# Cross-attention with six key tiles of 112, keys projected as differences that add up in the score banks

## The diff under test

The 154 context rows are padded by 6 rows to 672 keys, in six tiles of 112 where there were six of 128, the first overlapping the second by 96. Keys from the 225th on are projected from differences: column i of `kvD` is input i + 224 less input i. A score tile n of 2 or more adds its three passes to the scores of tile n - 2, which are still in its bank with the row's maximum taken off; the fourth pass is left to the first two tiles. The maxima are taken from the same keys: three products of 224 columns for each 128 queries, the second and third adding to the one two places earlier in its bank, so that there are 12 products and 12 reductions where there were 8. The products are spread between the passes, one after two passes and one after the third.

```diff
-MAIN = P + S
-KEYS = MAIN + RW
+PAD = 6
+C_LAT = PAD + CTX
+KEYS = C_LAT + S
-KT = 1 + MAIN // P
+KT = 6
+TW = KEYS // KT
+CHAINS = 2
+STEP = CHAINS * TW
+NSTEP = KT // CHAINS
+NM = QT * NSTEP
...
+    def max_place(n):
+
+        return CHAINS * (n // (CHAINS * NSTEP)) + n % CHAINS, n % (CHAINS * NSTEP) // CHAINS
...
-            nc.scalar.activation(kv_hi[:, b, :], kvT[:, b, :], ACT.Copy).then_inc(kv_high, 1)
+            for low, high, src in input_parts(b):
+                last = nc.scalar.activation(high, src, ACT.Copy)
+            last.then_inc(kv_high, 1)
...
+            nc.vector.tensor_tensor(kvD[:, b, :], kvT[:, b, STEP:], kvT[:, b, 0:KEYS - STEP], ALU.subtract).then_inc(kv_ready, 1)
...
-                dve.wait_ge(sm_done, u * 2 * QT + n + 1)
-                nc.vector.tensor_reduce(nm2[:, n // 2, n % 2, :], psX[n % 2][:, :].rearrange("p (h n) -> p h n", h=2)[:, :, 0:HALF],
+                t, c = max_place(n)
+
+                dve.wait_ge(sm_done, u * NM + n + 1)
+                nc.vector.tensor_reduce(nm3[:, t, :, c], psX[n % 2][:, :].rearrange("p (h n) -> p h n", h=2)[:, :, 0:STEP],
                                         AX.X, ALU.max, negate=True).then_inc(max_done, 1)
...
-            nc.vector.tensor_tensor(nmw[:, :, :, 0], nm2[:, :, 0, :], nm2[:, :, 1, :], ALU.min).then_inc(joined, 1)
+            nc.vector.tensor_reduce(nmw[:, :, :, 0], nm3[:, :, :, :], AX.X, ALU.min).then_inc(joined, 1)
...
         def max_scores(u, par, n):
-            t, a = divmod(n, 2)
+            t, c = max_place(n)
             for h in range(2):
                 r = slice(DH * h, DH * h + DH)
-                last = nc.tensor.matmul(psX[n % 2][:, 512 * h:512 * h + HALF], QH[par][r, P * t:P * t + P],
-                                        KH[par][r, HALF * a:HALF * a + HALF], start=True, stop=True)
+                last = nc.tensor.matmul(psX[n % 2][:, 512 * h:512 * h + STEP], QH[par][r, P * t:P * t + P],
+                                        KH[par][r, STEP * c:STEP * c + STEP], start=c == 0, stop=True,
+                                        skip_group_check=c > 0)
             last.then_inc(sm_done, 1)
...
-        def score_tile(u, par, n):
-            if n >= 2:
+        def score_passes(u, par, n, js):
+            if n >= 2 and js[0] == 0:
 
                 pe.wait_ge(exp_done, u * STU + n - 1)
-            cols = slice(KEY_AT[n], KEY_AT[n] + P)
-            parts = [(KH[par][:, cols], QH[par]), (KH[par][:, cols], QL[par]), (KL[par][:, cols], QH[par]), (KR[:, :], QR)]
-            for j, (k, q) in enumerate(parts):
+            cols = slice(TW * n, TW * n + TW)
+            parts = [(KH[par][:, cols], QH[par]), (KH[par][:, cols], QL[par]), (KL[par][:, cols], QH[par])]
+            if n < CHAINS:
+
+                parts.append((KR[:, 0:TW], QR))
+            for j in js:
+                k, q = parts[j]
                 for h in range(2):
                     r = slice(DH * h, DH * h + DH)
-                    last = nc.tensor.matmul(psS[n % 2][:, 512 * h:512 * h + S], k[r, :], q[r, :], start=j == 0,
-                                            stop=j == len(parts) - 1)
-            last.then_inc(st_done, 1)
+                    last = nc.tensor.matmul(psS[n % 2][0:TW, 512 * h:512 * h + S], k[r, :], q[r, :], start=n < CHAINS and j == 0,
+                                            stop=j == len(parts) - 1, skip_group_check=n >= CHAINS)
+            if js[-1] == len(parts) - 1:
+                last.then_inc(st_done, 1)
...
             score_tile(u, par, 0)
-
-            pe.wait_ge(v_out, u + 1)
-            score_tile(u, par, 1)
             if prev:
 
                 pe.wait_ge(on_done, u)
             max_scores(u + 1, other, 1)
-            score_tile(u, par, 2)
-            next_max(u + 1, other, (2, 3))
-            score_tile(u, par, 3)
-            next_max(u + 1, other, (4,))
-            score_tile(u, par, 4)
-            next_max(u + 1, other, (5,))
-            score_tile(u, par, 5)
-            next_max(u + 1, other, (6, 7))
+
+            pe.wait_ge(v_out, u + 1)
+            score_passes(u, par, 1, (0, 1))
+            next_max(u + 1, other, (2,))
+            score_passes(u, par, 1, (2, 3))
+            next_max(u + 1, other, (3,))
+            for n in range(2, KT):
+                score_passes(u, par, n, (0, 1))
+                next_max(u + 1, other, (2 * n,))
+                score_passes(u, par, n, (2,))
+                next_max(u + 1, other, (2 * n + 1,))
```

More of the change, by code:

```diff
@@ L25 @@
 RW = 32
-MAIN = P + S
-KEYS = MAIN + RW
+PAD = 6
+C_LAT = PAD + CTX
+KEYS = C_LAT + S
 HALF = KEYS // 2
-KT = 1 + MAIN // P
-KEY_AT = [0] + [RW + P * t for t in range(KT - 1)]
-C_LAT = RW + P
+KT = 6
[4 more added lines that the diff above has]
+NM = QT * NSTEP
 E_N, INTER = 16, 64
@@ L60, in build @@
     mcol_u8 = sb("mcol_u8", [P, 2, B], U8)
-    valid = sb("valid", [P, B, RW + P])
-    lat0 = sb("lat0", [P, B, RW + P])
+    valid = sb("valid", [P, B, C_LAT])
+    lat0 = sb("lat0", [P, B, C_LAT])
     kbias = sb("kbias", [P, 2, B])
@@ L71, in build @@
     kvT = sb("kvT", [P, B, KEYS])
-    kv_hi = sb("kv_hi", [P, B, KEYS], F32R)
-    kv_lo = sb("kv_lo", [P, B, KEYS], F32R)
+    kvD = sb("kvD", [P, B, KEYS - STEP])
+    lat_hi = sb("lat_hi", [P, B, S], F32R)
+    lat_lo = sb("lat_lo", [P, B, S], F32R)
+    kd_hi = sb("kd_hi", [P, B, KEYS], F32R)
+    kd_lo = sb("kd_lo", [P, B, KEYS], F32R)
     wqk = sb("wqk", [P, 2, P])
@@ L89, in build @@
     V = [sb(f"V{u}", [P, KT, P]) for u in range(2)]
-    nm2 = sb("nm2", [P, QT, 2, 2])
+    nm3 = sb("nm3", [P, QT, 2, NSTEP])
     nmw = sb("nmw", [P, QT, 2, DH])
@@ L179, in build, with input_parts @@
     key_halves = psS[0][:, :].rearrange("p (a n) -> p a n", a=2)[:, :, 0:HALF]
+    def max_place(n):
+        return CHAINS * (n // (CHAINS * NSTEP)) + n % CHAINS, n % (CHAINS * NSTEP) // CHAINS
+    def input_parts(b):
+        return [(kd_lo[:, b, 0:STEP], kd_hi[:, b, 0:STEP], kvT[:, b, 0:STEP]),
+                (kd_lo[:, b, STEP:], kd_hi[:, b, STEP:], kvD[:, b, :]),
+                (lat_lo[:, b, :], lat_hi[:, b, :], kvT[:, b, C_LAT:])]
     def routed(g):
@@ L216, in build @@
     block = ctx.enter_context(nc.Block())
-    PREP_POOL = 3 + 2 + 2
+    PREP_POOL = 4 + 2 + 2
     POOL_DONE = PREP_POOL + 3 + 2
@@ L228, in _ @@
         sp.dma_start(c_tok[:, :, 0, :], cx[:, 0:P, :].rearrange("b p d -> p b d")).then_inc(ld_c, 16)
-        sp.wait_ge(pre_pool, 3)
         sp.dma_start(c_tok[0:REM, :, 1, :], cx[:, P:CTX, :].rearrange("b p d -> p b d")).then_inc(ld_c, 16)
@@ L235, in _ @@
         sp.dma_start(x_tok[:, QT:TOK, :], x_tiles[:, QT:TOK, :]).then_inc(ld_x1, 16)
-        sp.dma_start(mcol_u8[:, 0, :], maskT[0:P, :]).then_inc(ld_mT, 16)
-        sp.dma_start(mcol_u8[0:REM, 1, :], maskT[P:CTX, :]).then_inc(ld_mT, 16)
+        sp.wait_ge(pre_pool, 4)
+        sp.dma_start(mcol_u8[PAD:TW, 0, :], maskT[0:TW - PAD, :]).then_inc(ld_mT, 16)
+        sp.dma_start(mcol_u8[0:C_LAT - TW, 1, :], maskT[TW - PAD:CTX, :]).then_inc(ld_mT, 16)
         sp.dma_start(w1s[:, :], w1).then_inc(ld_w13, 16)
@@ L291, in _ @@
         nc.gpsimd.memset(eps[:, :], EPS).then_inc(pre_pool, 1)
-        nc.gpsimd.memset(c_tok[0:RW, :, 1, :], 0.0).then_inc(pre_pool, 1)
-        nc.gpsimd.memset(mcol_u8[:, :, :], 0).then_inc(pre_pool, 1)
+        nc.gpsimd.memset(kvT[:, :, 0:PAD], 0.0).then_inc(pre_pool, 1)
+        nc.gpsimd.memset(mcol_u8[:, 0, :], 0).then_inc(pre_pool, 1)
+        nc.gpsimd.memset(mcol_u8[:, 1, :], 1).then_inc(pre_pool, 1)
         nc.gpsimd.memset(low4[:, :, :], 1.0).then_inc(pre_pool, 1)
@@ L312, in _ @@
         pool.wait_ge(ld_m, 16)
[L313 to L317, removed]
+        nc.gpsimd.tensor_copy(valid[:, :, PAD:], mrow_u8[:, :, :]).then_inc(mask_ready, 1)
+        nc.gpsimd.memset(valid[:, :, 0:PAD], 0.0).then_inc(mask_ready, 1)
+        pool.wait_ge(mask_ready, 2)
         nc.gpsimd.tensor_scalar(lat0[:, :, :], valid[:, :, :], -1.0, 1.0, ALU.mult, ALU.add).then_inc(mask_ready, 1)
@@ L337, in inputs_low @@
             pool.wait_ge(kv_high, b + 1)
-            nc.gpsimd.tensor_tensor(kv_lo[:, b, :], kvT[:, b, :], kv_hi[:, b, :].bitcast(F32), ALU.subtract)\
-                .then_inc(kv_low, 1)
+            for low, high, src in input_parts(b):
+                last = nc.gpsimd.tensor_tensor(low, src, high.bitcast(F32), ALU.subtract)
+            last.then_inc(kv_low, 1)
         def sums(u, par, split=True, tiles=KT):
@@ L346, in sums @@
             pool.wait_ge(exp_done, u * STU + 2)
-            nc.gpsimd.tensor_tensor(s[:, :, :], pr[:, 0], pr[:, 1], ALU.add).then_inc(sum_step if tiles > 2 else sum_done, 1)
+            nc.gpsimd.tensor_tensor(s[0:TW, :, :], pr[0:TW, 0], pr[0:TW, 1], ALU.add).then_inc(sum_step if tiles > 2 else sum_done, 1)
             for t in range(2, tiles):
@@ L351, in sums @@
                 pool.wait_ge(sum_step, u * (KT - 2) + t - 1)
-                nc.gpsimd.tensor_tensor(s[:, :, :], s[:, :, :], pr[:, t], ALU.add)\
```

(91 more changed lines are left out.)

## The program it belongs to

```python
kv_input = concatenate([layernorm(ctx), lat], axis=1)      # 154 + 512 rows
q, k, v = lat @ Wq, kv_input @ Wk, kv_input @ Wv           # 16 heads of 64
sim = einsum('bhqd,bhfd->bhqf', q * SCALE, k)
sim = sim - max(sim, axis=-1)                              # the row's maximum
alphas = softmax(where(mask, sim, -inf))
x = x + einsum('bhqf,bhfd->bhqd', alphas, v) @ Wo
x = x + ffn(layernorm(x))
```

## The kernel as it stood

| | |
|---|---|
| median of 3 runs | 390.61 us (388.27 to 390.63) |
| profiled execution | 387.58 us, its span 385.8 us |
| TensorE matmuls busy | 354.0 us (92%) |
| VectorE busy | 256.0 us (66%) |
| GpSimd busy | 208.9 us (54%) |
| ScalarE busy | 178.1 us (46%) |
| share of the last chain of waits | TensorE 83%, VectorE 7%, ScalarE 6% |

### One profiled run, no edit

The page is one execution under the profiler, slowest core; times in us unless marked ns, Lnnn a source line. Parts: engine busy times, 40 slices in busy tenths (PEclk is TensorE's granted clock), DMA queues, the critical chain, the costliest instruction groups (busy, mean ns, idle before and its releaser), DMA issues.

```text
span 385.8 us, 5937 instructions
## 1 busy us (share of the span) xinstructions
PE 354.0 (92%) x2113; PEld 213.6 (55%) x2113; DVE 256.0 (66%) x440; ACT 178.1 (46%) x223; POOL 208.9 (54%) x124
## 2 busy tenths in 40 slices
PE   0757999999999999999999999999999989799976
PEld 0336747465656656574747474747565544266542
DVE  5784848485766757585859495848486862568564
ACT  2243827263645545363727272727354555037330
POOL 3374769494949494857667584949493902000000
PEclk9999999999999999999999999999999999999999
DMA  6500000000000000000000000000000000600060
GB/s 172 181 8 26 8 14 9 20 17 14 14 14 14 14 15 15 15 14 27 2 27 2 27 7 21 7 20 14 0 14 2 7 0 27 201 3 2 27 212 37
DMA packets 13690, 12.22 MB, mean 32 GB/s; under 512 B 2260, under 2 KB 10952, under 8 KB 13672
## 3 DMA queue, kind: packets, MB, share of 16 engines
q1 hardware_dynamic: 13384, 11.92, 10.3%
q10 hardware_dynamic: 288, 0.07, 0.1%
HBM read 11.39 MB, written 0.59 MB: 31 GB/s over the span
## 4 chain that ended last, share of the span: by engine, by line
PE 83%; DVE 7%; ACT 6%; issue 2%; POOL 1%; DMA 1%; DVEq 0%
PE psX L976 21%; PE psS L966 21%; PE psX L940 6%; PE psS L933 6%; ACT PR L413 5%; PE psS L910 4%; PE psX L986 3%; PE psX L1005 3%; PE psX L897 2%; PE psS L915 2%; PE psX L899 2%; PE psX L898 2%; PE psX L954 2%; PE psS L976 1%; PE psS L916 1%
## 5 line engine op out<-in xcount | busy, mean ns | idle before, releaser
L352 POOL TENSOR_TENSOR SUM<-SUM,PR 128x1024 f32<-128x1024 f32 x60 | 142.3, 2372 | 5.5
L640 DVE TENSOR_REDUCE nm<-psX 128x2 f32<-128x672 f32 x128 | 104.6, 852 | 15.6 <-PE psX L940 14.4
L347 POOL TENSOR_TENSOR SUM<-PR 128x1024 f32<-128x1024 f32 x16 | 38.4, 2399 | 91.8 <-ACT PR L413 79.7
L976 PE MATMUL psX<-PR,V 128*64 128x512 f32 x360 | 83.2, 596 | 0.0
L413 ACT ACTIVATE PR<-psS,kbias 128x1024 f32<-128x1024 f32 x32 | 34.0, 1113 | 95.6 <-PE psS L966 95.6
L413 ACT ACTIVATE PR<-psS 128x1024 f32<-128x1024 f32 x64 | 65.8, 1028 | 11.8 <-PE psS L966 10.9
L620 DVE STREAM_TRANSPOSE dturn<-psX 128x512 f32<-128x512 f32 x15 | 10.8, 717 | 67.0 <-PE psX L986 67.0
L976 PEld LDWEIGHTS psX<-PR,V 128*64 128x64 f32 x360 | 24.6, 137 | 45.2 <-issue 45.2
L940 PE MATMUL psX<-KH,QH 64*128 64x336 f32 x256 | 43.2, 369 | 5.8 <-DVE kvT L572 2.3
L966 PE MATMUL psS<-QH,KH 64*128 64x512 f32 x192 | 40.0, 413 | 3.4 <-ACT PR L413 1.5
L940 PEld LDWEIGHTS psX<-KH,QH 64*128 64x128 f32 x256 | 24.8, 190 | 31.6 <-issue 13.2
(11 more groups left out here) (181 smaller groups left out, 482.5 us busy)
## 6 DMA issues: line engine op xcount, KB each, us to landing
PR<-comb_rows SPq DMA_DIRECT2D x32, 128.0 KB, 3.0
wqk<-in_wqkv SPq DMA_DIRECT2D x16, 128.0 KB, 2.1
wv<-in_wqkv SPq DMA_DIRECT2D x16, 64.0 KB, 1.8
wop<-in_wo SPq DMA_DIRECT2D x16, 64.0 KB, 1.8
w1s<-in_w SPq DMA_DIRECT2D x1, 544.0 KB, 5.2
w3s<-in_w SPq DMA_DIRECT2D x1, 544.0 KB, 7.7
x_tok<-in_xt SPq DMA_DIRECT2D x2, 256.0 KB, 4.4
acc<-in_xT SPq DMA_DIRECT2D x1, 512.0 KB, 8.3
```

Source lines behind the costliest of these rows:

```text
L347: nc.gpsimd.tensor_tensor(s[:, :, :], pr[:, 0], pr[:, 1], ALU.add).then_inc(sum_step if tiles > 2 else sum_done, 1)
L352: nc.gpsimd.tensor_tensor(s[:, :, :], s[:, :, :], pr[:, t], ALU.add)\
L640: nc.vector.tensor_reduce(nm2[:, n // 2, n % 2, :], psX[n % 2][:, :].rearrange("p (h n) -> p h n", h=2)[:, :, 0:HALF], AX.X, ALU.max, nega ...
L976: last = nc.tensor.matmul(value_bank(u)[cols, :], V[par][:, j, cols], PR[par][:, j, h, :], start=j == 0, stop=j == KT - 1)
```

## Timing with the edit

The kernel now needs 1.7% more time.

The kernel became slower: 395.87 us (median of 4 runs, 394.48 to 396.76) where the kernel before took 389.63 us (median of 4 runs: the three of the table above and one of 388.65 us); the ratio is 1.017 with a 95% interval of 1.0132 to 1.0207.

A forecast was written before the change was run, and what follows sets the result against it. TensorE looked like the bound, with VectorE's reductions expected to take the saved passes back. Waits of 5.6 us, perhaps 1 us at the start and some given back at the end made 390.6 + 6 = 396.6; predicted 396.5 us, 386 to 408.

The forecast's parts named there:

- the saved passes come back as waits: TensorE, each unit: it waits for VectorE where it saved passes, 14 units x 0.4 us = 5.6 us.
- their 0.93 us: TensorE, each unit: four score tiles of six lose their fourth pass, 4 x 0.23 = 0.93 us, about 15 us in 16 units.
- the last product waits for the last reduction but two: TensorE behind VectorE, two banks: the wait is for the tenth reduction, at 172.4 us at best, before for the sixth, 172.01.
- that term: VectorE's maxima: twelve reductions of 0.60 us cost 7.2 us where eight cost 6.6, shifting TensorE 0.3 to 0.4 us a unit.
- The step that failed: Each unit: VectorE takes the saved TensorE passes back; tighter hand-overs may add 0.1 us, and GpSimd's sums have no term.
- 1 us was forecast: Ahead of the first unit: the difference of keys and the longer splitting add perhaps 1 us.
- The last unit was to give some time back: Last unit, which has no maxima: it gives some time back, with no size stated.
- The rival: VectorE: shorter reductions with less fixed cost keep ahead of TensorE, 0.93 us a unit saved, about 376 us; faster by over 1%: 0.18.
- The other fear: TensorE: products of 224 columns could run slower than those of 336, making the kernel slower; no size given.

## Looking back

### Why the prediction was right, and where it was not

The kernel took 6.2 us more, 395.87 us in place of 389.63. The main cause lies in the units, one pair of heads each: fourteen of them became 0.34 us longer (4.7 of the 7.4 us between the two profiles; 18.63 us in place of 18.34 in the nine in the middle). The passes saved on TensorE were eaten up by the twelve reductions on VectorE, and the new order of instructions made the unit longer than it had been. Three kernels show it step by step:

- With the shorter score tiles alone, and the maxima taken from eight products and reductions as before, a unit took 17.91 us: the saved passes were worth 0.43 us.
- With twelve products and reductions, but the second score tile ahead of the first product that waits for the normalised output, it took 18.40 us: the reductions cost 0.49 us.
- With that product ahead of the second score tile, as in the change, it took 18.63 us: the order costs 0.23 us.

The order costs that in two ways. It closes a loop from the normalisation over the second score tile, its exponential and 12.2 us of sums on GpSimd to the denominators and the next normalisation. The first sum now starts 2.70 us after the normalisation, where it had been 1.86, and the loop lasts 18.63 us. It also leaves a gap of 0.2 us in the reductions, which would hold the unit at 18.54 us by themselves. Halving every reduction left the unit at 18.63 us; cutting two of the five sums in half brought it to 18.54 us, and to 18.47 us when the reductions were halved too. Another 1.5 us lie ahead of the first unit, 1.36 of them where GpSimd splits 1184 columns of inputs in place of 672. The last 1.2 us, at the end, hold a stretch at the lower clock and were not taken apart.

Point by point:

- That the saved passes come back as waits was right. TensorE now waits 0.49 us a unit for the normalised output alone. The four passes less in a unit were worth 0.43 us even without further reductions and not their 0.93 us: VectorE, from the normalisation on, was already that close behind TensorE.
- That the reductions start at the normalisation, and the last product waits for the last reduction but two, was right: with the second score tile put back, the twelve ran in one piece of 6.85 us and the last product waited for the tenth.
- The size of that term was wrong. The prediction took 0.60 us a reduction, of which 0.13 us fixed, and 0.3 to 0.4 us a unit from them. They ran 0.56 to 0.57 us apart, about two thirds of the 0.83 us of 672 elements, which leaves next to nothing fixed. With the second score tile put back the unit was 0.06 us longer than before (18.40 against 18.34). In the order of the change, with the sums cut, it was 0.2 us longer (18.54), with a gap of 0.2 us left in the reductions.
- The step that failed is that VectorE alone takes the passes back, with GpSimd's sums at nothing. The prediction read the new order as two products to each three passes and did not ask what the second score tile feeds. The order costs 0.23 us a unit, and 0.09 us came back when the sums alone were cut (18.63 to 18.54). The sums had 0.68 us to spare in the trace of before, and the order put their start 0.84 us later after the normalisation.
- Ahead of the first unit, 1 us was forecast and 1.5 us came. The last unit was to give some time back; from the last key projection to the end it took 1.2 us more.
- So 396.5 us lay close to 395.87 us partly by luck, with two errors that offset each other: too much for the reductions, nothing for the sums. The right total is no proof of the reason.
- The rival, 376 us if the reductions keep ahead, did not come about. With the score tile put back and the reductions halved at once the kernel took 384.13 us, 17.97 us a unit. The other fear, that products of 224 columns run slower, fell: two of them pass in 0.10 us, two of 336 in 0.15 us.

### What to carry to other kernels

When a change moves an instruction that waits, ask what stands behind it in its queue and what that feeds: here a product that waits 0.49 us for the normalised output was put ahead of a score tile, and so an exponential and 12.2 us of sums on another engine came into one loop with it; this order cost 0.23 us in each unit. An engine that is busy 54% of the time holds the kernel when its work is one chain in a loop as long as the unit. And where several loops are within 0.2 us of each other, one edit alone shows only the distance to the next loop: reductions of half the columns changed nothing and the old place of the score tile 0.23 us, while the two at once took 0.66 us off a unit.

### What the runs showed of the hardware

A small operation waited for a long one on another engine. The join of the maxima, a minimum of two arrays of 8 elements a partition, took 0.66 to 1.93 us before the change (median 1.79); as a reduction over 24 elements it takes 0.18 us each time. VectorE before:

```profile
173.89 1.77 DVE L649 TENSOR_TENSOR nmw<-nm 128x8 f32<-128x8 f32 x1
```

GpSimd at that time:

```profile
170.79 7.30 POOL L352 TENSOR_TENSOR SUM<-SUM,PR 128x1024 f32<-128x1024 f32 x3
```

These three sums take 2.43 us each, so the second ends at 175.65, and the join ends at 175.66. All 16 joins ended so, 0.02 to 0.04 us after an instruction of GpSimd. The reduction that stands in its place also runs beside a sum (at 177.54 in the unit shown after the change, where the sums run from 175.79 on) and is not held. The Trainium skill, "SBUF — State Buffer", section "Who interferes with whom", says that a VectorE instruction with two inputs from SBUF contends with a GpSimd instruction that reads SBUF, that the one that comes second is held back for the whole of the other, and that a reduction on trn2 never is. The trace agrees, with 1.77 us against 0.18 us. No run took this alone, and the 1.6 us do not show on TensorE: the transposes of the joined maxima began 0.86 us after the output projection ahead of them both before the change (157.17 to 158.03) and after it, in every unit.
